# A four-layer graph network: the gated layer's sums formed transposed and its products reordered, the first layer's selections shared, the third layer's residual on TensorE

## The diff under test

- First layer: the selections of half c = 1 move from GpSimd (four instructions) to VectorE (one), with the two small operations on `rel` that belong to them.
- Third layer: TensorE adds the node rows by a product with the identity ahead of the sums (`ident` against `nx_`), and ScalarE copies the result out (`bring_result`), where VectorE had added and copied out in one instruction (`residual`). In ScalarE's list the two copies stand between the edge messages and the relus of a later edge group. Stores of the result go one step later.
- Gated layer: the window is the stationary operand and `sel` the moving one, so the sums come out transposed; ScalarE copies them straight into `aT`. TensorE's four transposes of them per half and VectorE's copy per half are gone. Node transposes and products stand in another order. Edge work leads by 3 steps where it led by 5, windows are loaded 1 step ahead where it was 2, and gathers run 7 ahead where it was 9.

The diff, without renamings and without the prologues of single engines (eight columns of indentation are taken off):

```diff
@@ -127,6 +127,7 @@
 BUFS = 4
+LEAD_G, AHEAD_G, GATHERED_G = 3, 1, 7
 FIRST_STEPS, LAST_STEPS = 8, 9
...
@@ -745,7 +746,7 @@
-    def selections(eng, sel_made, sums_done, i, c, copied=None, fresh=None):
+    def selections(eng, sel_made, sums_done, i, c, copied=None, fresh=None, made_rel=None):
...
@@ -768,9 +769,17 @@
             return
+        if fresh is not None:
+            eng.wait_ge(fresh[i.phase], i.lap * (16 * NT) + 16 * NT)
+            eng.tensor_tensor(rel_now[:, c, :], win[:, i.phase, c * J:(c + 1) * J, D], rel[:, now],
+                              ALU.add).then_inc(made_rel[c], 1)
+            wait_apart(eng, made_rel[c], i.value + 1)
+            eng.tensor_copy(rel[:, now], rel_now[:, c, :])
         eng.tensor_tensor(sel[:, c], ids[:].rearrange("p (o q) -> p o q", o=1)
                           .broadcast_to([P, J, P]),
-                          rel[:, now].rearrange("p (w o) -> p w o", o=1).broadcast_to([P, J, P]),
+                          (rel[:, now] if fresh is None else rel_now[:, c, :])
+                          .rearrange("p (w o) -> p w o", o=1).broadcast_to([P, J, P]),
                           ALU.is_equal).then_inc(sel_made[c], 1)
...
@@ -801,10 +811,11 @@
-        sel_on_dve = ((), (0, 1), (1,))[kind]
+        sel_on_dve = ((1,), (0, 1), (1,))[kind]
         kl, sel_made = ([s[f"{q}{a}"] for a in range(2)] for q in ("kl", "sel"))
         row_w = MW if kind == 0 else D
+        stored = 2 if kind == 2 else 1
...
@@ -926,12 +937,13 @@
                     load_rows(sp, s["ndone"], ms, wl, i.plus(AHEAD), row_w)
-                if i.at_least(1):
-                    store(i.plus(-1))
+                if i.at_least(stored):
+                    store(i.plus(-stored))
                 if has(i, LEAD):
             steps(body)(sp)
-            store(number(LAST))
+            for i in range(ITERS - stored, ITERS):
+                store(number(i))
             for a in range(BUFS):
...
@@ -1027,6 +1039,15 @@
                     act.activation(hT[:], psum[:, 0, :], ACT.Copy).then_inc(s["eev"], 1)
+            def bring_result(i, c):
+                if c == 0 and i.at_least(BUFS):
+                    act.wait_ge(st[i.phase], i.lap * 16)
+                act.wait_ge(s["ndone"], i.value * 2 + (c + 1))
+                act.activation(res[:, i.phase, c * J:(c + 1) * J, 0:D],
+                               psum[:, 5 + c, :].rearrange("p (j d) -> p j d", j=J),
+                               ACT.Copy).then_inc(s["res"], 1)
...
@@ -1061,10 +1082,12 @@
                         edge_evacuate(i.plus(LEAD + 1))
+                    bring_result(i, 0)
+                    bring_result(i, 1)
+                    if has(i, LEAD + 2):
+                        edge_relu(i.plus(LEAD + 2))
                     if i.at_least(1):
                         root_half(act, "o", NT, i.plus(-1))
-                    if has(i, LEAD + 2):
-                        edge_relu(i.plus(LEAD + 2))
                     return
...
@@ -1210,16 +1233,17 @@
             for c in sel_on_dve:
-                selections(dve, sel_made, s["ndone"], number(0), c)
+                selections(dve, sel_made, s["ndone"], number(0), c, None, fresh, (s["rel0"], s["rel1"]))
             def finish(i, c):
-                residual(i, c)
+                if kind != 2:
+                    residual(i, c)
                 if c in sel_on_dve and has(i, 1):
-                    selections(dve, sel_made, s["ndone"], i.plus(1), c)
+                    selections(dve, sel_made, s["ndone"], i.plus(1), c, None, fresh, (s["rel0"], s["rel1"]))
...
@@ -1234,6 +1258,8 @@
                     return
+                if kind == 2 and i.at_least(2):
+                    scale_half(dve, "o", NT, i.plus(-2))
                 if kind == 2 and has(i, LEAD):
...
@@ -1243,10 +1269,12 @@
                     edge_messages(i.plus(LEAD))
-                if i.at_least(1):
+                if kind == 1 and i.at_least(1):
                     scale_half(dve, "o", NT, i.plus(-1))
             steps(body)(dve)
+            if kind == 2:
+                scale_half(dve, "o", NT, number(LAST - 1))
             result_stats(number(LAST))
...
@@ -1314,7 +1342,11 @@
                     pe.wait_ge(s["res"], i.value * 2 + (c - 1))
-                sums(pe, i, c, 5 + c, node_w if dense else None).then_inc(s["ndone"], 1)
+                if kind == 2:
+                    pe.wait_ge(nl[i.phase], i.lap * 16 + 16)
+                    pe.matmul(psum[:, 5 + c, :], ident[:], nx_[:, i.phase, c * J:(c + 1) * J, 0:D],
+                              start=True, stop=False)
+                sums(pe, i, c, 5 + c, node_w if dense else None, kind == 2).then_inc(s["ndone"], 1)
...
@@ -1419,18 +1451,18 @@
                 load_nodes(number(i))
-            for e in range(LEAD):
+            for e in range(LEAD_G):
                 store_messages(sp, s["msg"], ms, number(e), D)
-            for i in range(AHEAD):
+            for i in range(AHEAD_G):
                 load_rows(sp, s["agg"], ms, wl, number(i), D)
                     load_nodes(i.plus(NODES_AHEAD))
-                if has(i, AHEAD):
-                    load_rows(sp, s["agg"], ms, wl, i.plus(AHEAD), D)
-                if has(i, LEAD):
-                    store_messages(sp, s["msg"], ms, i.plus(LEAD), D)
+                if has(i, AHEAD_G):
+                    load_rows(sp, s["agg"], ms, wl, i.plus(AHEAD_G), D)
+                if has(i, LEAD_G):
+                    store_messages(sp, s["msg"], ms, i.plus(LEAD_G), D)
                 wait_apart(sp, s["new"], i.value * 2 + 2)
...
@@ -1439,18 +1471,22 @@
         def act_program(act):
-            def edge_relu(e):
+            def edge_relu(e, q):
                 a = e.par
-                act.wait_ge(ga[e.phase], e.lap * 32 * J + 32 * J)
+                if q == 0:
+                    act.wait_ge(ga[e.phase], e.lap * 32 * J + 32 * J)
                 if e.at_least(2):
-                    act.wait_ge(s["etr"], e.value - 1)
+                    if q == 0:
+                        act.wait_ge(s["etr"], e.value - 1)
                     act.wait_ge(s["dot"], e.value * 2 * J - 2 * J)
-                for out, rows in ((hs[:, a], gxw[:, e.phase]), (hd_of[a], gdw[:, e.phase])):
-                    for k in range(J):
-                        act.activation(out[:, k, :], rows[:, k, 0:D], ACT.Relu, bias=rows[:, k, D + 1:W],
-                                       scale=rows[:, k, D:D + 1]).then_inc(s["eh"], 1)
+                out, rows = ((hs[:, a], gxw[:, e.phase]), (hd_of[a], gdw[:, e.phase]))[q]
+                for k in range(J):
+                    act.activation(out[:, k, :], rows[:, k, 0:D], ACT.Relu, bias=rows[:, k, D + 1:W],
+                                   scale=rows[:, k, D:D + 1]).then_inc(s["eh"], 1)
...
@@ -1492,8 +1528,8 @@
-                    act.wait_ge(s["atr"], g)
-                act.activation(summed, psum[:, 1, :], ACT.Copy).then_inc(s["base"], 1)
+                    act.wait_ge(s["sums"], g)
+                act.activation(aT[:], psum[:, 1, :], ACT.Copy).then_inc(s["aT"], 1)
...
@@ -1518,33 +1554,40 @@
             act.wait_ge(s["bias"], 1)
-            edge_relu(number(0))
-            for e in map(number, range(LEAD)):
-                edge_relu(e.plus(1))
+            for q in range(2):
+                edge_relu(number(0), q)
+            for e in map(number, range(LEAD_G)):
+                for q in range(2):
+                    edge_relu(e.plus(1), q)
                 edge_sigmoid(e)
+            evacuate_h(number(0), 0)
             def body(i):
                     gates(i.plus(-1), 1)
-                evacuate_h(i, 0)
                 evacuate_sums(i, 0)
                     candidate(i.plus(-1), 1)
-                if has(i, LEAD + 1):
-                    edge_relu(i.plus(LEAD + 1))
-                if has(i, LEAD):
-                    edge_sigmoid(i.plus(LEAD))
-                if has(i, LEAD):
-                    edge_messages(i.plus(LEAD))
+                if has(i, 1):
+                    node_relu(i.plus(1), 0)
+                evacuate_h(i, 1)
+                if has(i, LEAD_G):
+                    edge_sigmoid(i.plus(LEAD_G))
+                    edge_messages(i.plus(LEAD_G))
                 gates(i, 0)
-                evacuate_h(i, 1)
                 evacuate_sums(i, 1)
                 candidate(i, 0)
+                if has(i, LEAD_G + 1):
+                    edge_relu(i.plus(LEAD_G + 1), 0)
                 if has(i, 1):
-                    node_relu(i.plus(1), 0)
+                    evacuate_h(i.plus(1), 0)
+                if has(i, LEAD_G + 1):
+                    edge_relu(i.plus(LEAD_G + 1), 1)
+                if has(i, 1):
                     node_relu(i.plus(1), 1)
...
@@ -1634,21 +1669,19 @@
             def body(i):
-                if has(i, LEAD):
-                    bring_hT(i.plus(LEAD))
+                if has(i, LEAD_G):
+                    bring_hT(i.plus(LEAD_G))
                 if i.at_least(1):
```

(61 more changed lines are left out.)

## What the kernel has to compute

```python
h = relu(layernorm(x)); x = x + L0(h)    # relational: 8 edge types, one 128x128 weight each, mean by type
h = relu(layernorm(x)); x = x + L1(h)    # 16 edge types over 2 bases, and a self weight
h = relu(layernorm(x)); x = x + L2(h)    # tensor product of 9 edge attributes with h[src]; sum over dst
h = relu(layernorm(x)); x = x + L3(h)    # gated, below

# L3
att = sigmoid(h[src] @ W_att[:d] + h[dst] @ W_att[d:] + b_att)
aggregated = segment_sum((h[src] @ W_msg + b_msg) * att, dst)
gi = aggregated @ W_ih.T + b_ih;  gh = h @ W_hh.T + b_hh
r = sigmoid(i_r + h_r);  z = sigmoid(i_z + h_z);  n = tanh(i_n + r * h_n)
h_new = (1 - z) * n + z * h
return gamma * (h_new - mean) * rsqrt(var + eps) + beta   # over all nodes
```

## The kernel as it stood

| | before |
|---|---|
| median of 3 runs | 2813.79 us (2812.93 to 2814.57) |
| profiled execution | 2811.14 us, its span 2809.7 us |
| busy over the span | PE 78%, DVE 72%, ACT 62%, POOL 56% |
| 300 to 400 us, first layer | PE 90.07, DVE 77.18, ACT 55.96, POOL 84.42 us busy, clock 1.00 |
| 950 to 1050 us, second layer | PE 88.19, DVE 74.64, ACT 87.02, POOL 52.73 us busy, clock 1.00 |
| 1450 to 1550 us, third layer | PE 70.36, DVE 96.36, ACT 66.78, POOL 75.84 us busy, clock 0.87 |
| 2050 to 2150 us, gated layer | PE 96.33, DVE 83.20, ACT 82.55, POOL 58.26 us busy, clock 1.00 |
| one step of the first layer | 13.8 us (29 steps' worth of its groups in the 400 us from 300 us on) |
| one step of the third layer | 8.6 us (35 steps' worth of its groups in the 300 us from 1350 us on) |
| one step of the gated layer | 16.58 us (its edge transposes start at 2003.06 and at 2019.64 us) |

### Profiler output for the unedited kernel

The page is one execution under the profiler, slowest core; times in us unless marked ns, Lnnn a source line. Parts: engine busy times, 40 slices in busy tenths (PEclk is TensorE's granted clock), DMA queues, the critical chain, the costliest instruction groups (busy, mean ns, idle before and its releaser), DMA issues. The chain is left out here.

```text
span 2809.7 us, 58988 instructions
## 1 busy us (share of the span) xinstructions
PE 2182.5 (78%) x13734; PEld 1757.9 (63%) x13734; DVE 2020.3 (72%) x4951; ACT 1736.8 (62%) x4659; POOL 1585.3 (56%) x2172
## 2 busy tenths in 40 slices
PE   1688889889859888847676663699999999998454
PEld 0588888888849888836666662355555555554343
DVE  6567778777727777648999993488888888876332
ACT  0255555555539888837666652588888888875332
POOL 0578888888765455127777755765555555400122
PEclk9999999999969999978989885799999999999555
DMA  0456655655648888746887874445444444431998
GB/s 15 110 153 176 177 172 171 177 169 169 175 117 260 263 265 267 239 147 180 248 243 240 244 232 131 120 146 151 149 142 135 150 148 142 128 125 57 372 409 331
DMA packets 495820, 522.92 MB, mean 186 GB/s; under 512 B 56056, under 2 KB 410880, under 8 KB 495680
## 3 DMA queue, kind: packets, MB, share of 16 engines
q1 hardware_dynamic: 457264, 430.58, 47.9%
q0 software_dynamic: 38416, 90.78, 12.2%
HBM read 339.91 MB, written 181.24 MB: 185 GB/s over the span
## 5 line engine op out<-in xcount | busy, mean ns | idle before, releaser
L787 PE MATMUL psum<-wide,sel 128*128 128x128 f32 x3136 | 532.9, 288 | 28.2 <-DMA wide<-rows_later 13.8
L855 POOL DMA_INDIRECT wide<-x_w,src_at x392 | 379.8, 969 | 173.1 <-issue 83.3
L787 PEld LDWEIGHTS psum<-wide,sel 128*128 128x128 f32 x3136 | 453.1, 204 | 34.9 <-DMA wide<-rows_later 18.0
L786 PE MATMUL psum<-w_all,nhT 128*128 128x128 f32 x1568 | 316.1, 284 | 122.2 <-POOL rel L768 49.4
L765 POOL TENSOR_SCALAR sel<-ids,rel_now 128x128 f32<-128x128 f32 x588 | 346.7, 604 | 31.4 <-POOL rel_now L759 20.5
L786 PEld LDWEIGHTS psum<-w_all,nhT 128*128 128x128 f32 x1568 | 242.4, 195 | 142.0 <-ACT nhT L1007 60.7
L1397 POOL DMA_INDIRECT wide<-x_w,src_at x196 | 218.9, 1117 | 84.6 <-issue 44.8
L1163 DVE TENSOR_TENSOR wide<-psum,wide 128x512 f32<-128x512 f32 x294 | 197.9, 685 | 85.9 <-PE psum L787 81.0
L855 POOL DMA_INDIRECT wide<-in_x,src_at x196 | 190.0, 969 | 86.7 <-issue 46.4
L1397 POOL DMA_INDIRECT wide<-x_w,dst_at x196 | 198.0, 1010 | 63.5 <-issue 61.7
L391 POOL DMA_DIRECT2D out_x<-wide x49 | 43.5, 888 | 320.3 <-DVE wide L383 304.7
(11 more groups left out here) (178 smaller groups left out, 5702.3 us busy)
## 6 DMA issues: line engine op xcount, KB each, us to landing
wide<-x_w SPq DMA_DIRECT2D x196, 520.0 KB, 13.7
x_w<-wide SPq DMA_DIRECT2D x147, 520.0 KB, 3.0
wide<-rows_later SPq DMA_DIRECT2D x1176, 64.0 KB
rows_later<-wide SPq DMA_DIRECT2D x147, 256.0 KB
wide<-rows_first SPq DMA_DIRECT2D x392, 64.5 KB
wide<-in_x SPq DMA_DIRECT2D x49, 512.0 KB
newT<-wide SPq DMA_DIRECT2D x49, 512.0 KB, 3.1
wide<-newT SPq DMA_DIRECT2D x49, 512.0 KB, 11.7
```

Of the source, the lines that this page charges most:

```text
L786: pe.matmul(o, nhT[:, c, j * P:(j + 1) * P], node_w, start=True, stop=False)
L787: mm = pe.matmul(o, sel[:, c, j, :], win[:, i.phase, c * J + j, 0:D], start=node_w is None, stop=True)
L855: pool.indirect_dma_start(gx_[:, e.phase, k, :], None, x_in, bass.IndirectOffsetOnAxis(src_at[:, a, k:k + 1], 0)).then_inc(ga[a], 16)
```

## Measured

The edit hardly moved the run time (+0.4%).

The changed kernel takes 2825.7 us (median of 7 runs, 2820.3 to 2829.7) where the kernel before takes 2813.8 us; the ratio is 1.004, with a 95% interval of 1.0029 to 1.0052. It is slower by 0.4%. The profiled execution has a span of 2819.5 us (2809.7 before).

What follows compares the result with a forecast made beforehand. The prediction took each layer's steps as bounded by another engine and summed by layer: -48 first, +55 third, -26 gated steps, -17 prologue and last steps, giving -36 and 2780 us, 8 times in 10 within 2735 to 2830.

Steps and rivals of the forecast that it cites:

- First layer, forecast 48 us less: First layer: half of GpSimd's selections on VectorE ends TensorE's wait, 1.3 us of a 13.8 us step, over 44 to 49 steps.
- Third layer, forecast 55 us more: Third layer: copy, relus, root and first message part bind TensorE and ScalarE into one chain, 9.9 against 8.6 us, 44 steps.
- Gated layer, forecast 43 us less: Gated layer: fewer transposes and late windows, 26 us less over 46 steps; fewer prologue groups, more last-step edge work, 17 less.
- I estimate that this holds the step near 16.0 us: Gated layer: window loads issued only after the previous step's store (6.8 us, plus landing) hold the step above about 15.2 us.
- The start of the layer: Gated layer's prologue: two fewer groups of 11 us each, bound by gathers; 17 us less together with more last-step edge work.
- The way to the other side: Third layer's chain at 10.6 us a step (+88) and late windows eating the gated gain: about 2835 us; slower 0.21.

## Review

### Why the prediction was wrong

The forecast was 2780 us, 36 us faster by its own sum, with a chance of 0.72 for faster; measured were 2825.7 us, 12 us slower than the 2813.8 before. That lies inside the forecast's range of 2735 to 2830 us, but on the other side of the kernel before. The main cause of the outcome is the third layer: it takes 546.6 us where it took 478.5, and with that layer alone put back the kernel takes 2758.0 us. Its cause in turn is a loop through the lists of TensorE and ScalarE in which ScalarE's relus stand: with the relus of a later edge group ahead of the two copies of the result, and nothing else changed, the kernel takes 2750.5 us. Most of what parts the outcome from the forecast, though, is not the third layer's loss, which was forecast in kind and nearly in size, but a loss in the gated layer's steps, which was not: 29 of 46 us.

- **First layer, forecast 48 us less, measured 41.5 less.** The forecast said that TensorE's wait for GpSimd's selections would go. It went, and a step fell from 13.8 to 12.6 us (12.7 forecast). VectorE was forecast to stay below TensorE, at 11.7 us of a step; it is busy for 96.8% of the time, 12.2 us of a step, and TensorE for 96.3%. Where the missing 6.5 us are is open: the steps from 200 to 680 us are as short as forecast.
- **Third layer, forecast 55 us more, measured 68 more.** The forecast said that relieving the busiest engine, VectorE, would not help, since the change binds TensorE and ScalarE into one loop: TensorE's last sum of the step, ScalarE's copy of it, its relus, its root (for the norm of the result before) and its first message part, TensorE's third of the four edge products, and on to the next last sum. The trace shows it: 3.6 us from the last sum to the third product (3.5 forecast) and 7.1 us from there to the next copy (7.0 forecast) in a step in which part of the work ran at the low clock, 10.7 us in all; 9.0 to 9.2 us in steps at full clock (8.8 forecast); 10.1 us in the mean, against 9.9 forecast. In detail the forecast missed one branch: behind the root stands not only ScalarE's message part but VectorE's scaling of the result, which now waits for the root ahead of VectorE's own share of the messages; that share ends 0.3 us after ScalarE's part and is what releases the third product. One reading was wrong: the forecast had the relus of the kernel before run while TensorE still works, but TensorE stood idle then, for 2.81 us, waiting for VectorE; that idle time cost nothing, since VectorE, 96% busy, set the step. The loop is shown by three runs: order of the relus changed, 2750.5 us; identity products (two of 0.86 us of TensorE a step) left out, 2762.1 us; all put back, 2758.0 us. The Trainium skill, page "Perfetto Trace Analysis", section "Identifying the Most-Contended Engine", takes the engine of highest occupancy as the one to optimize first. That engine was VectorE, 96% busy here; it was relieved to 74%, and the stage became 68 us longer. Here the measurement decides against going by occupancy alone. With the relus in their other place the stage takes 474.3 us, against 479.9 us with the whole change to it undone; that difference is small beside the spread of the runs (2750.0 to 2758.5 and 2755.4 to 2759.1 us), so a gain from the relief is not clearly shown.
- **Gated layer, forecast 43 us less, measured 15.5 less.** This is the step that failed: "I estimate that this holds the step near 16.0 us". VectorE's message bias, once in each step with edge work, comes every 17.0 us in the mean from 1862 to 2491 us, where it came every 16.5 us before. From the first to the last reset gate (ScalarE's first sigmoid) it is 805.3 us where it was 797.1, 8 more. The forecast for this stretch was 21 us less: 26 less for the steps, and 5 more for more edge work in the last ones (it had 17 less for these and the start together, 22 of it for two groups at the start). The forecast saw that windows loaded one step ahead come late, and had the 6.8 us from the store of `newT` to the last load issued, but gave no sum for its 16.0 us and left out the way from the sums back to that store. The store waits for VectorE's update, which stands in VectorE's list behind the message bias, which waits for TensorE's edge products, which stand behind the very sums that wait for the windows. So the circle closes within one step: 5.1 us from the sums to the bias, 3.1 to the store, 6.9 to the last load issued, and 1.7 until the sums start, 16.76 us. With windows two steps ahead (and the edge work leading by four) a step takes 15.67 us and the kernel 2774.8 us: 51 us less. The Trainium skill, page "DMA: Bandwidth & Descriptors", section "Rules for kernel authors", says to issue a DMA early and wait for it late; this run agrees. The start of the layer, two edge groups of the prologue fewer, was forecast at 22 us less and gained 23.7 us (first reset gate 71.9 us after the third layer's end, 95.6 before).
- **The sum.** The forecast missed by 29.2 us between the gated layer's first and last gate, 13.1 in the third layer and 6.5 in the first, less 1.7 at the gated layer's start and 1.5 in the final stage, 46 us in all: with -36 forecast that makes +10 us, the difference of the two spans. The way to the other side that the forecast named, a longer loop in the third layer and late windows that eat the gated gain (about 2835 us), is in kind what happened. Mending either one alone makes the kernel faster than the one before (2750.5 us with the relus ahead, 2774.8 us with the windows two steps ahead); both together were not run.

### What to carry to other kernels

When work moves to another engine, ask not only how busy that engine is but where in its list the work is put, and what stands behind it: an instruction that waits for the end of a step can drag everything behind it into the step's loop, and work that depends on nothing in the step (here the relus of a later edge group) is better placed ahead of it. If every engine of a stage is well under full after the busiest was relieved, look for such a circle and write down its terms; each can be cut, and here cutting one was enough. An idle time of TensorE is no proof of a loop: it waited 2.5 us a step before the change too, while VectorE set the step. When a lead over loads is shortened, follow the release of the load's issue back through all lists, until it meets the consumer or doesn't: if it meets it, the whole path is the new step.

### What was not expected of the hardware

- TensorE's clock makes up part of the third layer's loop, though it is no lower than before the change: from 1400 to 1500 us it is 0.88 in both, and in both TensorE waits 2.5 us a step before its third product (69.6 us in 28 steps before, 60.2 in 24 after, from 1350 to 1600 us). Some of the work runs at the lower of the two levels, 1.2 GHz where the other is 2.4: the same four transposes of the changed kernel took 0.60 us in one step (at 1503.36) and 1.06 us in the next (at 1513.12). Before, VectorE set the step; in the changed kernel TensorE stands in the loop, and steps of 9.0 to 9.2 us at full clock stand beside others of 10.5 to 10.8 us. With the relus ahead, that wait was 0.92 to 1.1 us, the granted clock of the same stretch 1.00, and each step 8.5 us. So of the 1.7 us a step that the new order gave, 0.5 to 0.7 are the difference at full clock, and the rest is low clock that no longer occurs. The kernel without the identity products kept its wait of 2.4 to 2.6 us and a clock of 0.90, though TensorE had less to do.
- The issue of the window loads takes long by itself. In the changed gated layer, 1.9 us pass between the end of the node load's issue (2117.78) and the first of the eight window loads (1.8 to 1.9 us in the kernel before, 1.9 us with the windows two steps ahead); the program loads their places into registers there, but what the time goes to is not shown. The eight issues take 3.97 us; from the store to the last issue it is 6.9 us of the 16.76 us circle.
